# A graph network's first two message layers: the update's intermediate moves from SBUF to PSUM bank 4

### What is the reference?

```python
h = jnp.maximum(_layernorm(x, axis=-1), 0.0)
# layer 0 ("conv")
h0 = jnp.matmul(h, weight) * norm
agg = jax.ops.segment_sum(h0[src], dst, num_segments=N_NODES)
x = x + jax.nn.relu(agg * norm + bias)
h = jnp.maximum(_layernorm(x, axis=-1), 0.0)
# layer 1 ("sage"): xn is h scaled by its degree, mean the scaled sum of xn[s] over r
combined = jnp.concatenate([h, x_updated], axis=-1)
x = x + (combined @ W + b)
```

### Which lines change?

The intermediate `o` of the update was a buffer of two slots in SBUF. It becomes a view of PSUM bank 4, which these layers didn't use, with one slot for all steps. The product writes it, the bias operation reads and writes it, and the residual operation reads it.

```diff
-                o = tb("o", [P, 2, HS, F])
+                o = bank[4][:, 0:HS * F].rearrange("p (t f) -> p t f", t=HS)
...
-                        v.tensor_tensor(o[:, s, :, :], po, wide((norm if conv else send_root)[:, tl]), ALU.mult).then_inc(o_free, 1)
+                        v.tensor_tensor(o, po, wide((norm if conv else send_root)[:, tl]), ALU.mult).then_inc(o_free, 1)
                         v.drain()
-                        v.tensor_tensor(o[:, s, :, :], o[:, s, :, :], rowb((b0 if conv else b1)[:, :]), ALU.add)
+                        v.tensor_tensor(o, o, rowb((b0 if conv else b1)[:, :]), ALU.add)
                         v.drain()
                         if conv:
-                            v.scalar_tensor_tensor(xn[:, s, :, :], o[:, s, :, :], 0.0, x_sb[:, tl, :], ALU.max, ALU.add).then_inc(x_ok, 1)
+                            v.scalar_tensor_tensor(xn[:, s, :, :], o, 0.0, x_sb[:, tl, :], ALU.max, ALU.add).then_inc(x_ok, 1)
                         else:
-                            v.tensor_tensor(xn[:, s, :, :], o[:, s, :, :], x_sb[:, tl, :], ALU.add).then_inc(x_ok, 1)
+                            v.tensor_tensor(xn[:, s, :, :], o, x_sb[:, tl, :], ALU.add).then_inc(x_ok, 1)
```

### What does the profiler show before the change?

The page is one execution under the profiler, slowest core; times in us unless marked ns, Lnnn a source line. Parts: engine busy times, 40 slices in busy tenths (PEclk is TensorE's granted clock), DMA queues, the critical chain, the costliest instruction groups (busy, mean ns, idle before and its releaser), DMA issues. The chain is left out here.

```text
span 4872.4 us, 83123 instructions
## 1 busy us (share of the span) xinstructions
PE 3738.3 (77%) x25450; PEld 3357.5 (69%) x25450; DVE 3384.4 (69%) x8271; ACT 2090.5 (43%) x5274; POOL 2879.4 (59%) x2974
## 2 busy tenths in 40 slices
PE   5720476748888799999939999895888688868888
PEld 5620466647878577777626766695888688868888
DVE  8978577766777799999968888783444344435544
ACT  6836244434444344444428888661222122212222
POOL 0001577747776677777515555447777577757775
PEclk9965687868989899999969999757888798888988
DMA  8014578756776454454423333365666466646665
GB/s 216 21 26 80 127 185 183 188 132 150 159 161 152 108 117 114 117 118 117 91 39 75 75 75 73 85 152 113 137 135 137 101 137 136 137 105 132 134 135 111
DMA packets 1646958, 583.01 MB, mean 120 GB/s; under 512 B 1549591, under 2 KB 1583254, under 8 KB 1646298
## 3 DMA queue, kind: packets, MB, share of 16 engines
q1 hardware_dynamic: 925878, 297.74, 26.9%
q10 hardware_dynamic: 636612, 195.74, 17.3%
q0 software_dynamic: 84064, 84.64, 8.7%
HBM read 381.77 MB, written 209.21 MB: 121 GB/s over the span
## 5 line engine op out<-in xcount | busy, mean ns | idle before, releaser
L2001 POOL DMA_INDIRECT early<-node_g,src_w x1173 | 1115.1, 951 | 424.4 <-issue 356.6
L2218 POOL DMA_INDIRECT early<-node_g,src_w x782 | 759.9, 972 | 297.9 <-issue 249.1
L1116 POOL DMA_INDIRECT fscat<-node_g,early x392 | 371.3, 947 | 192.5 <-issue 111.7
L2581 PE MATMUL bank<-early,faS 128*128 128x264 f32 x1568 | 375.3, 392 | 79.5 <-DVE early L2703 78.4
L2581 PEld LDWEIGHTS bank<-early,faS 128*128 128x128 f32 x1568 | 290.8, 191 | 163.0 <-issue 79.5
L1220 ACT ACTIVATE fsy<-bank 128x512 f32<-128x512 f32 x448 | 240.1, 544 | 379.0 <-DVE fslz L1265 201.3
L2262 PE MATMUL bank<-l0S,l0msg 128*128 128x128 f32 x1568 | 264.1, 346 | 165.3 <-issue 67.3
L2262 PEld LDWEIGHTS bank<-l0S,l0msg 128*128 128x128 f32 x1568 | 254.4, 258 | 172.1 <-issue 119.3
L2043 PE MATMUL bank<-l5S,l5msg 128*128 128x128 f32 x1568 | 230.5, 316 | 103.7 <-issue 68.8
L2043 PE MATMUL bank<-l3S,l3msg 128*128 128x128 f32 x1568 | 231.5, 317 | 101.8 <-issue 60.7
L2043 PE MATMUL bank<-l4S,l4msg 128*128 128x128 f32 x1568 | 229.8, 315 | 96.3 <-issue 62.1
(11 more groups left out here) (369 smaller groups left out, 10639.7 us busy)
## 6 DMA issues: line engine op xcount, KB each, us to landing
edge_h<-early SPq DMA_DIRECT2D x280, 224.0 KB
node_g<-amax ACTq DMA_DIRECT2D x224, 224.0 KB
early<-edge_h SPq DMA_DIRECT2D x168, 256.0 KB
early<-node_g,src_w POOLq DMA_INDIRECT x1955
l0msg<-edge_a ACTq DMA_DIRECT2D x56, 256.0 KB
l0msg<-edge_h SPq DMA_DIRECT2D x56, 256.0 KB
l1msg<-edge_h SPq DMA_DIRECT2D x56, 256.0 KB
alpha<-edge_h SPq DMA_DIRECT2D x56, 256.0 KB
```

Source lines behind the costliest of these rows:

```text
L1116: pool.indirect_dma_start(out=cat[:, s, t, 0:F], out_offset=None, in_=node_g, in_offset=bass.IndirectOffsetOnAxis(ap=src_i[:, col], axis=0 ...
L2001: pool.indirect_dma_start(out=ring[:, n % RING, t, :], out_offset=None, in_=table_in, in_offset=bass.IndirectOffsetOnAxis(ap=src_w[:, n * ...
L2218: pool.indirect_dma_start(out=ring[:, n % RING, t, :], out_offset=None, in_=table_in, in_offset=bass.IndirectOffsetOnAxis(ap=src_w[:, n * ...
L2581: ins = nc.tensor.matmul(bank[g % RING][:, 0:MW], S[:, s, BAND * t + q, :], M[:, s, t + q, :], start=(q == 0), stop=(q == BAND - 1))
```

### How long did it take before?

| | us |
|---|---|
| median of 3 runs | 4874.95 (4870.29 to 4879.8) |
| the profiled execution's own time | 4874.43 |
| its span in the trace | 4872.4 |
| window 560 to 1050 us (layer 0): DVE / PE / POOL / ACT busy | 384.05 / 346.42 / 346.85 / 227.41 |
| window 1105 to 1590 us (layer 1): DVE / PE / POOL / ACT busy | 369.24 / 400.13 / 348.41 / 229.47 |

### What was expected?

GpSimd's 782 row gathers were taken to set the pace of the two message layers. Gathers shorter by 19.6 us, with 1.6 us left for waits and longer PSUM writes, gave 4874.95 - 18 = 4857 us, range 4849 to 4868 us.

### Faster or slower?

New time over old: 0.997, so close to no change.

The changed kernel took 4860.01 us (median of 12 runs, 4851.06 to 4873.88), the kernel before 4874.78 us beside it (12 runs, 4870.29 to 4882.06). The ratio is 0.997, with a 95% interval of 0.9962 to 0.9978: 14.8 us less. The span of the profiled execution is 4859.3 us.

What follows compares the result with a forecast made beforehand.

Steps and rivals of the forecast that it cites:

- The size of the gathers' gain: In the two message layers, 782 gathers fall from a mean of 972 to 947 ns, 19.6 us in all.
- The losses for which it left 1.6 us: Allowance of 1.6 us for gathers' waits behind the normalisation's small operations and for VectorE's longer PSUM writes.
- VectorE's operations keep their length: The 224 bias and residual operations of both layers stay near 0.62 us; PSUM writes may lengthen some a little, off the path.
- The way to the other side: PSUM writes and drains make VectorE's loop set the step: some 0.3 us more on 112 steps, about 4885 us; slower: 0.03.
- A fixed tail behind the last gather: Each of the two message layers ends a fixed time after its last gather; no size given for that tail.

### Why was the prediction right, and what it sized wrong?

The prediction was 4857 us, 4849 to 4868 us; 4860.0 us were measured. The main cause is the one it named. GpSimd issues 782 row gathers one after the other in these layers, and a gather that starts while VectorE runs an operation with both operands in SBUF waits for most of that operation. The change put one operand of the bias operation and of the residual operation into PSUM, the gathers' mean fell from 972 to 947 ns, and their sum by 19.5 us.

That the two SBUF operands are what held the gathers is shown by putting them back in one operation at a time. With the bias operation alone, 41 gathers that started inside it were long (over 0.97 us) and none inside the residual operation; with the residual operation alone, 40 inside that one and none inside the other. Beyond these, only the first two gathers of layer 0 were long, as in the kernels before and after the change. The gathers' sums rose by 9.3 and 11.2 us, the times to 4865.4 and 4867.4 us. Giving the 2.02 us operation of VectorE that builds the 0/1 matrices two SBUF operands cost 147.7 us of gathers and 134 us of time (one run), at an unchanged length of that operation.

**The size of the gathers' gain** was right: 782 x 25 ns = 19.6 us were expected and 19.5 us came. The prediction took the 947 ns from the median before; once no operation of this width holds a gather, mean and median agree (947 and 946 ns). The losses for which it left 1.6 us, waits behind the small operations of the normalisation and longer PSUM writes, don't show in the gathers.

**VectorE's operations keep their length**: right. The bias operation takes 633 ns on PSUM where it took 626 and 628 ns. Whether part of that, some 0.7 us over 112 operations by an estimate from these means, is in the longer waits at the layers' ends wasn't tried. The way to the other side, in which VectorE's loop grows by 0.3 us a step, did not happen.

**A fixed tail behind the last gather, so that the whole gain arrives**: this step was wrong, and its price was small here. The prediction held that nothing but the gathers sets a layer's length. In the traces 14.2 of the 19.5 us had arrived when the next stage began, because the waits behind the last gathers grew by 1.7 us after layer 0 and by 3.6 us after layer 1. That GpSimd never waited showed that nothing held the gathers back; it did not show that the work behind them could go faster. In layer 0 it can't: with 27 gathers left out there (34 us less of gathering), the kernel took 4867.2 us, no less than the 4860.0 us of the change, and the wait between the layers' gathers grew from 50.4 to 77.1 us. In layer 1 the same cut gave some 20 of 34 us, and the wait behind the last gather grew from 44.2 to 54.1 us. So after the change the work behind the gathers of layer 0 is about as slow as the gathers are: a further 34 us taken off them there brought nothing.

How the missing 5.3 us split between the layers, and what of them is chance, isn't settled. The code of layer 0 in the changed kernel took 539.5 us in one execution and 543.5 us in another (of the kernel that leaves gathers out in layer 1 alone), with waits of 50.4 and 54.6 us; that of layer 1 took 533.2 us and 529.0 us (the latter in the kernel that leaves gathers out in layer 0 alone). Layer 0 took 547.9 us before the change, and 552.1 us with the residual operation put back, though its gathers were 4.1 us shorter there. So the forecast lies within 3 us of the median partly by luck: the gathers' gain was sized rightly, but none of its terms held that only some three quarters of it would arrive. Which engine's loop sets layer 0's length stays open.

The Trainium skill states the mechanism in "SBUF — State Buffer", section "Who interferes with whom": a VectorE instruction with two SBUF inputs contends with a GpSimd instruction that reads SBUF, and one with at most one SBUF input, outside the two-port modes, does not. The traces agree on both: a gather that started inside the residual operation took 1.29 us when both operands of that operation lay in SBUF, and 0.94 us when one lay in PSUM. The gathers' row numbers lie in SBUF; that their being read is the point was not tried apart. The same page of the Trainium skill, in "Summary: rules for kernel authors", lets the one that issues second wait until the first has finished; here the gather's extra time was that remainder less 0.13 us, and an operation of VectorE that started over 0.02 us behind a gather's start did not wait for it, as the last section shows.

### What carries over to other kernels?

Where GpSimd issues indirect DMAs without a pause, look for those that are longer than the median and see which VectorE operation was running when they started; if it reads two SBUF operands, moving one of them to PSUM took the wait away here at nearly the same VectorE time (633 ns for 626 to 628 ns). This kernel has more of them: in the last typed layer 23 gathers of the changed kernel, by 5.8 us in all, are long inside the operation that adds x there, whose two operands lie in SBUF. What taking that away would give wasn't tried. The expected loss per operation is worked out from its length and the distance of the gathers' starts: for the 2.02 us operation that builds the 0/1 matrices, half of the 1.25 us from start to start and 0.13 us were taken off, which gave 1.26 us, and 147.7 us in 112 operations, 1.32 us each, were measured. An engine that never waits is ahead of the others, but how much of its gain arrives depends on how much faster the rest can go; cutting some of its work in one stage at a time shows that.

### What did the runs show of the hardware that was not expected?

The hold is nearly one-sided. In the kernel before, 149 bias and residual operations of VectorE, with two SBUF operands each, started while a gather was under way. The 9 that started within 0.02 us of the gather's start took 0.64 to 0.65 us; the other 140 took 0.62 or 0.63 us, as those without any gather did. The other way round, four gathers started 0.01 to 0.04 us behind the start of such an operation: they took their usual 0.95 us, and the operation took 0.66 to 0.69 us. From 0.05 us behind its start on, the gather waited to nearly the operation's end. When the 2.02 us operation that builds the 0/1 matrices had two SBUF operands, a gather that started 0.99 us into it took 1.85 us.
